# Rotary products taken from the projection's PSUM bank, with the score scale in the tables

**Profiler page.** One profiled execution on the slowest core, in us unless ns is written; L12 is line 12 of the kernel. 1 busy time (PEld: TensorE's weight loads), 2 busy tenths in 40 slices (PEclk: granted clock), 3 DMA queues, 4 the chain that ended last, 5 costly groups with the idle time before them and its releaser, 6 DMA issues.

```text
span 410.2 us, 5836 instructions; the slowest of 8 cores (405.6 to 410.2 us)
## 1 busy us (share of the span) xinstructions
PE 390.2 (95%) x1960; PEld 291.2 (71%) x1960; DVE 243.3 (59%) x461; ACT 241.4 (59%) x527; POOL 141.8 (35%) x144
## 2 busy tenths in 40 slices
PE   1989979989999999999999999999999999999996
PEld 1568568645687657676554888888888888888885
DVE  3698978997988888878889574662301311111013
ACT  1355868898999999899976384574442122222220
POOL 3133975563779185830654400030314000000000
PEclk9999989998999999999999999999999999999999
DMA  7997555343251525264634580000000110000002
GB/s 204 304 298 241 146 138 118 82 112 83 62 123 41 141 66 119 50 136 130 185 127 141 194 245 12 0 0 2 1 2 0 42 62 0 0 2 0 0 2 103
DMA packets 21290, 38.08 MB, mean 93 GB/s; under 512 B 3960, under 2 KB 7546, under 8 KB 20428
## 3 DMA queue, kind: packets, MB, share of 16 engines
q1 hardware_dynamic: 18060, 31.41, 28.8%
q10 hardware_dynamic: 3200, 6.29, 4.7%
HBM read 23.50 MB, written 2.17 MB: 63 GB/s over the span
## 4 chain that ended last, share of the span: by engine, by line
PE 84%; DVE 6%; DMA 3%; issue 2%; POOL 1%; SPq 1%; ACT 1%; ACTq 0%; DVEq 0%; POOLq 0%
PE banks L970 21%; PE banks L977 21%; PE banks L380 9%; PE banks L456 7%; PE banks L472 6%; PE banks L487 6%; PE banks L404 5%; PE banks L392 5%; DMA x_res<-in_x 2%; DVE h_b L1586 1%; DVE h_t_lo L1404 1%; DMA q_stack<-q_stack 1%; PE banks L357 1%; PE banks L507 1%; POOL h_t_lo L1932 1%
## 5 line engine op out<-in xcount | busy, mean ns | idle before, releaser
L1474 DVE TENSOR_REDUCE neg_max<-banks 128x1 f32<-128x512 f32 x128 | 83.6, 682 | 17.4 <-PE banks L456 16.5
L1829 DVE TENSOR_TENSOR act_t_lo<-act,act_t_hi 128x512 fp32r<-128x512 f32 x32 | 22.6, 705 | 113.8 <-ACT act_t_hi L1319 113.8
L1065 ACT ACTIVATE banks<-banks,neg_max 128x512 f32<-128x512 f32 x128 | 85.2, 668 | 6.3 <-DVE neg_max L1474 5.8
L1058 ACT ACTIVATE probs<-banks 128x512 f32<-128x512 f32 x128 | 71.1, 601 | 14.4 <-PE banks L472 12.2
L1311 ACT ACTIVATE act<-banks,vecs 128x512 f32<-128x512 f32 x32 | 22.0, 688 | 97.7 <-PE banks L970 93.1
L456 PE MATMUL banks<-k_stack,q_stack 97*128 97x512 f32 x128 | 49.4, 417 | 3.4 <-issue 2.4
L970 PE MATMUL banks<-h_t_hi,w_hi 128*128 128x512 f32 x128 | 50.3, 393 | 0.5 <-POOL h_t_lo L1932 0.5
L970 PE MATMUL banks<-h_t_hi,w_lo 128*128 128x512 f32 x128 | 49.9, 390 | 0.0
L970 PE MATMUL banks<-h_t_lo,w_hi 128*128 128x512 f32 x128 | 49.8, 389 | 0.0
L977 PE MATMUL banks<-w_hi,act_t_lo 128*128 128x512 f32 x128 | 49.8, 389 | 0.0
L977 PE MATMUL banks<-w_hi,act_t_hi 128*128 128x512 f32 x128 | 49.8, 389 | 0.0
(11 more groups left out here) (147 smaller groups left out, 708.5 us busy)
## 6 DMA issues: line engine op xcount, KB each, us to landing
ada<-in_ada_w SPq DMA_DIRECT2D x4, 1024.0 KB, 11.2
w<-in_ff_w ACTq DMA_DIRECT2D x4, 1024.0 KB, 6.8
o<-recip_scratch SPq DMA_DIRECT2D x32, 64.0 KB, 2.1
w<-in_ff_w SPq DMA_DIRECT2D x2, 1024.0 KB, 8.5
out<-x_res SPq DMA_DIRECT2D x8, 256.0 KB, 2.1
q_stack<-part_hi SPq DMA_DIRECT2D x28, 64.0 KB, 2.0
k_stack<-part_hi SPq DMA_DIRECT2D x28, 64.0 KB, 2.0
q_stack<-q_stack SPq DMA_DIRECT2D x7, 256.0 KB, 3.1
```

What stands on the lines that cost most here:

```text
L1058: nc.scalar.activation(probs(u, s)[:, hh, :], second_bank(u, i)[0][:], ACT.Exp).then_inc(exp_done, 1)
L1065: nc.scalar.activation(first[i % 3][:], first[i % 3][:], ACT.Exp, bias=neg_max[:, half, i:i + 1], accum_out=sums[:, half, i:i + 1]).then_i ...
L1474: nc.vector.tensor_reduce(neg_max[:, half, i:i + 1], first[i % 3][:], AX_X, ALU.max, negate=True).then_inc(max_done, 1)
L1829: nc.vector.tensor_tensor(act_t[1][:, j % RING, :], act32[:, j % 2, :], f32(act_t[0][:, j % RING, :]), ALU.subtract).then_inc(act_lo_done, 1)
```

**Starting point.**

| | before |
|---|---|
| median of three executions | 412.02 us (411.5 to 413.26) |
| span of the profiled execution, slowest core | 410.2 us |
| spans of its eight cores | 405.6 to 410.2 us |
| mean granted TensorE clock of the cores | 0.992 to 1.000 |
| TensorE (PE) busy | 390.2 us, 95% |
| VectorE (DVE) busy | 243.3 us, 59% |
| ScalarE (ACT) busy | 241.4 us, 59% |
| GpSimd (POOL) busy | 141.8 us, 35% |
| share of the chain that ended last: PE, DVE, DMA | 84%, 6%, 3% |

**Task.**

```python
def _apply_rotary(x, sin, cos):
    xe, xo = (x[..., ::2], x[..., 1::2])
    re = xe * cos - xo * sin
    ro = xo * cos + xe * sin
    return jnp.stack((re, ro), axis=-1).reshape(x.shape)

h = _ada_norm(x, cond, ln1_g, ln1_b, ada1_w, ada1_b)
q = _split_heads(h @ wq + bq)
k = _split_heads(h @ wk + bk)
v = _split_heads(h @ wv + bv)
q = _apply_rotary(q, sin, cos)
k = _apply_rotary(k, sin, cos)
scores = jnp.einsum('bhqd,bhkd->bhqk', q, k) / np.sqrt(HD).astype(np.float32)
attn = jax.nn.softmax(jnp.where(attn_mask[:, None, None, :], scores, -jnp.inf), axis=-1)
out = jnp.einsum('bhqk,bhkd->bhqd', attn, v)
x = residual + merged(out) @ wo + bo
h = _ada_norm(x, cond, ln2_g, ln2_b, ada2_w, ada2_b)
return x + jax.nn.gelu(h @ ff_w1 + ff_b1, approximate=False) @ ff_w2 + ff_b2
```

**Change tried.** In units 1 to 3, and for the first query tile of unit 0, VectorE shuffles straight out of the PSUM bank, and two fused operations add the bias and multiply by the tables: one from the bank with cosine, one in place on the shuffled tile with sine and a bias of swapped pairs. The copy out of the bank is dropped. GpSimd (VectorE for the first tile) only adds the two products. The tables hold the square root of the score scale, for queries and keys alike. The wait for the tile before (`rot_done`) now stands ahead of the whole piece, and the pieces have new places in VectorE's order.

```diff
+            def rotate_bank(n, half, j):
                 dve.wait_ge(qk_done, 4 * n + j + 1)
-                dve.wait_ge(q_stacked if j % 2 == 0 else k_stacked, STACKED * ((4 * n + j) // 2))
+                if n > 0:
+                    dve.wait_ge(rot_done, 4 * n + j)
+                    dve.wait_ge(q_stacked if j % 2 == 0 else k_stacked, STACKED * ((4 * n + j) // 2))
+                else:
+                    dve.wait_ge(consts_in, 32)
...
-                if j % 2 == 0:
-                    nc.vector.tensor_scalar(raw_tile(n, j), qk_bank(n, j)[:], SCALE, column(name, m), ALU.mult, ALU.add).then_inc(raw_done, 1)
-                else:
-                    nc.vector.tensor_scalar(raw_tile(n, j), qk_bank(n, j)[:], column(name, m), None, ALU.add).then_inc(raw_done, 1)
+                tile, bank = swapped_tile(n, j), qk_bank(n, j)[:]
+                nc.vector.stream_shuffle(tile, bank, SWAP).then_inc(swap_done, 1)
+                nc.vector.scalar_tensor_tensor(raw_tile(n, j), bank, column(name, m), cos[:], ALU.add, ALU.mult).then_inc(raw_done, 1)
+                dve.wait_ge(swap_done, 4 * n + j + 1)
+                nc.vector.scalar_tensor_tensor(tile, tile, column(f"{name}_pairs", m), sin[:], ALU.add, ALU.mult).then_inc(sin_done, 1)
...
             def rotated(n, j):
-                pool.wait_ge(swap_done, 4 * n + j + 1)
                 tile = raw_tile(n, j)
-                nc.gpsimd.tensor_tensor(tile, tile, cos[:], ALU.mult).then_inc(cos_done, 1)
-                pool.wait_ge(cos_done, 4 * n + j + 1)
+                if n == 0:
+                    pool.wait_ge(swap_done, j + 1)
+                    nc.gpsimd.tensor_tensor(tile, tile, cos[:], ALU.mult).then_inc(cos_done, 1)
+                    pool.wait_ge(cos_done, j)
+                else:
+                    pool.wait_ge(raw_done, 4 * n + j + 1)
                 pool.wait_ge(sin_done, 4 * n + j + 1)
                 nc.gpsimd.tensor_tensor(tile, tile, swapped_tile(n, j), ALU.add).then_inc(rot_done, 1)
```

ScalarE's order in the start loses `raw_qk(0, 0, 0)`. VectorE's order, the start and the first part of unit 0 as an example (units 1 and 2 alike: one piece where a copy and a rotation stood apart):

```diff
-                rotate(0, 0)
+                rotate_bank(0, 0, 0)
                 rotated_start(0)
...
-                raw_qk(1, 1, 0)
-                rotate(1, 0)
+                rotate_bank(1, 1, 0)
                 split_max(0, 0)
-                raw_qk(1, 1, 1)
                 reciprocals(0, 0, 0)
+                rotate_bank(1, 1, 1)
 
             def unit_0():
                 maxima(0, 0, 16, 17, 18)
-                rotate(1, 1)
                 maxima(0, 0, 19)
```

The tables:

```diff
-    return np.tile(np.repeat(cos, 2, axis=0), (GRP, 1)), np.tile(signed, (GRP, 1))
+    share = np.float32(SCALE ** 0.5)
+    return np.tile(np.repeat(cos * share, 2, axis=0), (GRP, 1)), np.tile(signed * share, (GRP, 1))
```

More of the change, by code:

```diff
@@ L51 @@
 for _name, _cols in (("ada1_b", 2 * KC), ("ada2_b", 2 * KC), ("ln1_g", KC), ("ln1_b", KC), ("ln2_g", KC), ("ln2_b", KC),
-                     ("bq", KC), ("bk", KC), ("bv", KC), ("ff_b1", NF), ("cond", KC * B)):
+                     ("bq", KC), ("bk", KC), ("bq_pairs", KC), ("bk_pairs", KC), ("bv", KC), ("ff_b1", NF), ("cond", KC * B)):
     VECS[_name] = slice(VEC_COLS, VEC_COLS + _cols)
@@ L201, in build @@
         w_hi_done, w_lo_done = sem("w_hi_done"), sem("w_lo_done")
-        const_set, cond_set, bq_scaled = sem("const_set"), sem("cond_set"), sem("bq_scaled")
+        const_set, cond_set = sem("const_set"), sem("cond_set")
         ada_done, ada_copied, ada_t_done = sem("ada_done"), sem("ada_copied"), sem("ada_t_done")
@@ L1076, in raw_qk @@
                         act.wait_ge(arrived, STACKED_START)
-                if n == j == 0:
-                    act.wait_ge(bq_scaled, 1)
+                if n == 0 and j == 1:
+                    act.wait_ge(raw_done, 1)
                 name, m = "bq" if j % 2 == 0 else "bk", 2 * half + j // 2
-                nc.scalar.activation(raw_tile(n, j), qk_bank(n, j)[:], ACT.Identity, scale=SCALE if j % 2 == 0 else 1.0,
-                                     bias=column(name, m)).then_inc(raw_done, 1)
+                nc.scalar.activation(raw_tile(n, j), qk_bank(n, j)[:], ACT.Identity, bias=column(name, m)).then_inc(raw_done, 1)
             def o_hi(u, half, g):
@@ L1132, in start @@
                 weight_half_hi('wv', 0)
-                raw_qk(0, 0, 0)
                 raw_qk(0, 0, 1)
@@ L1404, in split_start @@
                 nc.vector.tensor_tensor(h_t[1][:, c, :], h32_start[:, c, :], f32(h_t[0][:, c, :]), ALU.subtract).then_inc(h_lo_done, 1)
-            def raw_qk(n, half, j):
+            def rotate_bank(n, half, j):
                 dve.wait_ge(qk_done, 4 * n + j + 1)
-                dve.wait_ge(q_stacked if j % 2 == 0 else k_stacked, STACKED * ((4 * n + j) // 2))
+                if n > 0:
[3 more added lines that the diff above has]
+                    dve.wait_ge(consts_in, 32)
                 if n == 1 and j < 2:
@@ L1415, in raw_qk @@
                 name, m = "bq" if j % 2 == 0 else "bk", 2 * half + j // 2
-                if j % 2 == 0:
-                    nc.vector.tensor_scalar(raw_tile(n, j), qk_bank(n, j)[:], SCALE, column(name, m), ALU.mult, ALU.add).then_inc(raw_done, 1)
-                else:
-                    nc.vector.tensor_scalar(raw_tile(n, j), qk_bank(n, j)[:], column(name, m), None, ALU.add).then_inc(raw_done, 1)
-            def rotate(n, j):
[L1423 to L1427, removed]
+                tile, bank = swapped_tile(n, j), qk_bank(n, j)[:]
[3 more added lines that the diff above has]
+                nc.vector.scalar_tensor_tensor(tile, tile, column(f"{name}_pairs", m), sin[:], ALU.add, ALU.mult).then_inc(sin_done, 1)
+            def rotate(n, j):
+                dve.wait_ge(consts_in, 32)
+                dve.wait_ge(raw_done, j + 1)
                 tile = swapped_tile(n, j)
@@ L1442, in rotated_start @@
                 tile = raw[:, j % 2, :]
-                dve.wait_ge(swap_done, j + 1)
-                nc.vector.tensor_tensor(tile, tile, cos[:], ALU.mult).then_inc(cos_done, 1)
-                dve.wait_ge(cos_done, j + 1)
+                if j > 0:
+                    dve.wait_ge(swap_done, j + 1)
+                    nc.vector.tensor_tensor(tile, tile, cos[:], ALU.mult).then_inc(cos_done, 1)
+                    dve.wait_ge(cos_done, j)
+                else:
+                    dve.wait_ge(raw_done, 1)
                 dve.wait_ge(sin_done, j + 1)
@@ L1610, in start @@
                 nc.vector.tensor_copy(cond[:, :, 0:B], vecs[:, VECS['cond']].rearrange('p (c b) -> p c b', b=B)).then_inc(cond_set, 1)
-                nc.vector.tensor_scalar(vecs[:, VECS['bq']], vecs[:, VECS['bq']], SCALE, None, ALU.mult).then_inc(bq_scaled, 1)
                 norm_stats(0, 0)
@@ L1668, in unit_0 @@
                 maxima(0, 0, 26, 27)
-                raw_qk(1, 1, 2)
+                rotate_bank(1, 1, 2)
                 maxima(0, 0, 28)
-                rotate(1, 2)
                 v_copy(1, 1, 2)
                 maxima(0, 0, 29, 30)
-                raw_qk(1, 1, 3)
                 maxima(0, 0, 31)
-                rotate(1, 3)
+                rotate_bank(1, 1, 3)
                 recip_copy(0, 0)
@@ L1698, in unit_0 @@
                 maxima(1, 1, 9, 10, 11, 12, 13, 14, 15)
-                raw_qk(2, 0, 0)
+                rotate_bank(2, 0, 0)
                 split_max(1, 0)
-                rotate(2, 0)
             def unit_1():
                 maxima(1, 1, 16, 17, 18)
-                raw_qk(2, 0, 1)
+                rotate_bank(2, 0, 1)
                 maxima(1, 1, 19, 20)
-                rotate(2, 1)
                 maxima(1, 1, 21)
@@ L1715, in unit_1 @@
                 maxima(1, 1, 29, 30)
-                raw_qk(2, 0, 2)
+                rotate_bank(2, 0, 2)
                 maxima(1, 1, 31)
-                rotate(2, 2)
-                raw_qk(2, 0, 3)
+                rotate_bank(2, 0, 3)
                 maxima(2, 0, 0, 1, 2)
-                rotate(2, 3)
                 v_copy(2, 0, 2)
@@ L1731, in unit_1 @@
                 o_lo(0, 0, 1)
-                raw_qk(3, 1, 0)
+                rotate_bank(3, 1, 0)
                 recip_copy(1, 1)
                 maxima(2, 0, 14)
-                rotate(3, 0)
                 maxima(2, 0, 15)
@@ L1741, in unit_2 @@
                 maxima(2, 0, 17, 18)
-                raw_qk(3, 1, 1)
                 split_max(2, 0)
-                rotate(3, 1)
+                rotate_bank(3, 1, 1)
                 maxima(2, 0, 19, 20, 21, 22, 23, 24)
@@ L1750, in unit_2 @@
                 maxima(2, 0, 28, 29, 30)
-                raw_qk(3, 1, 2)
+                rotate_bank(3, 1, 2)
                 maxima(2, 0, 31)
-                rotate(3, 2)
                 add_out(0, 0, 0)
                 maxima(3, 1, 0, 1)
-                raw_qk(3, 1, 3)
                 maxima(3, 1, 2)
-                rotate(3, 3)
+                rotate_bank(3, 1, 3)
                 recip_copy(2, 0)
@@ L2357, in packed_vectors @@
             packed[:, cols] = cond.reshape(B, KC, P).transpose(2, 1, 0).reshape(P, KC * B)
```

(2 more changed lines are left out.)

**Outcome.** The edit cost 0.76% of the run time.

| | before | after |
|---|---|---|
| median, eight executions each | 413.29 us (411.5 to 415.15) | 416.31 us (414.4 to 417.24) |
| ratio to before, 95% interval | | 1.0076 [1.0047, 1.0105] |
| span of the profiled execution, slowest core | 410.2 us | 413.8 us |
| spans of its eight cores | 405.6 to 410.2 us | 411.0 to 413.8 us |
| TensorE / VectorE / ScalarE / GpSimd busy | 390.2 / 243.3 / 241.4 / 141.8 us | 390.5 / 240.1 / 241.5 / 121.5 us |

What follows compares the result with a forecast made beforehand. It took TensorE as the bound where it is fully busy, with gains only at the start and over 50 to 110 us: 412.0 less 0.6 less 2.2 plus 1.0 gives 410.2 us, range 406.5 to 413.5.

Steps and rivals of the forecast that it cites:

- VectorE's work per tile stays near 2.2 us and GpSimd loses 21 us: Per rotary tile VectorE swaps three operations for three of about 750 ns; GpSimd loses twelve products of 1787 ns.
- the first query tile gives 0.6 us: At the start, ScalarE's copy of 688 ns leaves the first query tile's path, giving 0.6 us.
- the path to the rotated tile shortens: From bank to rotated tile, about 1 us less per tile, more where maxima stood between the parts.
- this gives 2.2 us between 50 and 110 us: Over 50 to 110 us, part of TensorE's idle time and low clock there is won back: 2.2 us.
- The idle time of 2.43 us in front: Ahead of unit 1's second tile: a wait for unit 0's stack, 2.43 us, which the change leaves alone.
- a longer hold and longer pieces cost 1 us over twelve tiles: Banks held 0.75 us longer and VectorE pieces of 2.2 us while three score banks wait: 1 us lost over twelve tiles.
- no other engine can shorten this stretch: Over 110 to 150 us TensorE is busy all 40 us, so no engine beside it can shorten that.
- The way to a slower kernel that the prediction named: Longer VectorE pieces starve TensorE in units 1 and 2, 0.25 us per tile over twelve: 415 us; slower had chance 0.20.

Runs made afterwards that it cites:

- the four kernels that ran together: Changed kernel with: units 1 to 3 put back 0.9999; one bank read 1.0082; second swapped buffer and earlier places 1.0076; those two together 1.0065 (ratios to before).
- the last two kernels: Changed kernel with the rotation taken apart on VectorE: with one bank read 0.9970 of before; with two reads and a second swapped buffer 1.0039.

**Why the prediction was wrong.**

**The main cause.** In units 1 to 3 the change drew the copy and the rotation of each tile, which had stood apart on VectorE with maxima between, into one piece of 2.2 us (shuffle, cosine product, sine product) with a wait for GpSimd's sum at its head. The maxima behind it come late; ScalarE, with its fixed order, idles for them and delivers its exponentials late; TensorE, which had no slack there, waits. The number that shows it: with only one read of the bank (the shuffle then read the cosine table, so the result is not the full rotation) and the same operations on VectorE, the kernel took 1.0082 of before in one piece and 0.9970 taken apart. From 99.6 to 222.1 us TensorE's idle time for ScalarE was 0.21 us in the kernel before, 0.88 us in the changed one, 1.19 us with one read in one piece, and 0.20 us with one read taken apart. At one place in unit 2, looked at in all of them, the three maxima that follow start 3.67 us after the first operation on the bank in the kernel before, 5.54 us in the changed one, 5.83 us with one read in one piece, and 3.67 us with one read taken apart. Of the 1.9 us that the change adds there, 0.93 us are the wait for GpSimd's sum. The rest is the fourth tile's shuffle and sine product, which moved ahead of the maxima (about 1.3 us from start to start), less 0.30 us that VectorE idled there before.

**The second cause** is the second read of the bank. It holds the bank 0.62 us longer, and TensorE waits for it: it loses 0.62 us at 101.5 us on every core, and its idle time for a bank from 99.6 to 222.1 us is 0.98 us, as large as that for ScalarE. Its price depends on the first: in one piece it made no difference that could be measured (1.0076 with two reads, 1.0082 with one, each to within 0.003). The waits for the bank went, but those for ScalarE grew from 0.88 to 1.19 us and the lag grew as much as before. Taken apart, the two-read kernel took 1.0039 and the one-read kernel 0.9970, 2.8 us apart. The two-read kernel's first part is also 0.65 us longer, so this is the price of the read with its length, not of the hold alone.

Point by point:

- That VectorE's work per tile stays near 2.2 us and GpSimd loses 21 us was right: 740, 733 and 742 ns for the three operations, and 20.3 us less busy time on GpSimd. The Trainium skill, page "VectorE: DVE Perf Modes", section "The perf-mode tier table", puts the shuffle, and `tensor_tensor` on fp32 data, at the same rate (1x) from SBUF and from PSUM. For the shuffle the trace agrees: 740 ns from the bank and from SBUF.
- That the first query tile gives 0.6 us was right in kind: the matmuls ran 0.4 us ahead at 51.6 us. That is too small to show in the time (ratio 0.9999 with that part alone, within 0.0025), and in the changed kernel it was used up before 82 us.
- That the path to the rotated tile shortens was right: 0.8 to 2.4 us in units 2 and 3. **That this gives 2.2 us between 50 and 110 us is the first step that failed.** The idle time of 2.43 us in front was known to be a wait for the stack of unit 0, and behind it TensorE did not wait for the rotated tiles of unit 1: the second of them was summed 5.7 us sooner after its projection (4.84 in place of 10.55 us on core 4), and nothing was won by it. Between 51.6 and 99.6 us TensorE idled 4.4 us a core before and after, 1.25 us of it now for banks that VectorE still read. The lag at 104.4 us was 0.8 us to the bad. The low clock stayed too: over 50 to 80 us core 4, the slowest before, had a mean of 0.94 in both kernels, and the slowest core after had 0.89.
- **That a longer hold and longer pieces cost 1 us over twelve tiles is the second step that failed, and the one that decided the sign.** They cost 2.9 us from 99.6 us on, over the tiles of units 2 and 3 alone: two of them lost 0.62 us at a held bank and 0.58 us at late maxima. The row that TensorE is busy for all 40 us from 110 to 150 us was read as "no other engine can shorten this stretch". It also says that nothing there hides a delay, and that half was not priced. The sum counted VectorE's busy time, which did not change, where the time of the next maxima was what TensorE and ScalarE lived on.
- The way to a slower kernel that the prediction named, longer pieces on VectorE that starve TensorE in units 1 and 2, is half of what happened, the other half being the held bank; it was priced at 415 us (416.31 measured, from a start that was 1.3 us higher), and slower had a chance of one in five.

What stays open: taken apart, three things move at once, the length without a maximum, the place of the wait for GpSimd's sum, and the start of four of the twelve tiles, which is earlier. The last alone did not help in unit 3, where two whole pieces put earlier lost more; in unit 1 it was not tried. A second buffer that takes the wait away in units 2 and 3 saved 1.1 us of lag in unit 2 with two reads, but two pieces had been put earlier in the same kernel and lost 0.9 us in unit 3, so neither edit was timed by itself. With one read, the same second buffer, the two earlier places and the pieces left whole, the ratio was still 1.0065. The first comparison, 1.0082 against 0.9970, is between kernels that ran at different times on different chips, each beside the kernel before. Between 50 and 99 us the single steps differ from core to core with the wait for the stack of unit 0 and the low clock behind it, and that stretch was taken no further than the sums of idle time given here.

**What to carry to other kernels.**

When operations of an engine in the middle of a pipeline are fused or drawn together, its busy time says nothing of the cost. List what the engine serves between the old parts, and read from the timeline when the next of these comes before and after: here the same 2.2 us of work, drawn together, moved it by 1.9 us. Where the engine that sets the time has no gap, each such shift is to be priced (this one cost TensorE 0.58 us at once), and a result that comes sooner is worth nothing unless somebody waits for it. If a bank is to be read twice, take both reads where the copy was and leave the rest where it was. Here even that took 1.0039 of the kernel before: none of the full rotations that read the bank twice was as fast as one copy into SBUF, which gives the bank back 0.62 us sooner.

**What was unexpected of the hardware.**

Two causes on one path did not add. Taking the second read away alone gave nothing that could be measured, and it was worth 0.7% once the order was mended; a test of the read alone against the changed kernel would have cleared it.

In the traces of all six experiments, and in neither of the first two kernels, the granted clock had stretches at 0.81 of full speed, neither of the two levels (1.2 and 2.4 GHz), while TensorE was fully busy. In the kernel with units 1 to 3 put back, core 1, and then in the kernel before, core 1 (columns as above):

```profile
232.00:250.00 18.00, 18.00 (x70) 14.97 (x69) 12.48 (x21) 11.41 (x20) 0.00 (x0) 0.81 0.51 162
```

```profile
232.00:250.00 18.00, 18.00 (x81) 14.89 (x81) 12.53 (x21) 12.43 (x22) 0.00 (x0) 1.00 0.46 147
```

70 matmuls in place of 81 in the same 18 us. In the four kernels that ran together every core had such stretches; in the last two kernels they were fewer. The kernel before took 416.29 us beside those four, 413.60 us beside the last two and 413.29 us beside the changed kernel, which is why only ratios to its own neighbour are used. The Trainium skill, page "TensorE: Matmul & The Clock Gate", Part 1, tells of a peak-current limiter that takes a whole die to 13/16, or 0.81, and holds it while the load lasts. The value agrees. Here it came in stretches of 3.4 to 20.9 us under a load that went on to the end, and not always on all four cores of a die at once; the measurement decides.
